# A new order for the main part of a four-layer kernel, and unread products beside the steps of its scan

**Profiler page.** How to read it: one execution, slowest core, us unless ns; L and a number is a source line. 1 busy time by engine, 2 the same in 40 slices (tenths; PEclk the granted TensorE clock), 3 DMA queues, 4 the chain that set the end, 5 groups by cost and what they waited for, 6 DMA issues and landing times. The chain is left out here.

```text
span 3030.4 us, 50406 instructions
## 1 busy us (share of the span) xinstructions
PE 2663.9 (88%) x18092; PEld 1968.6 (65%) x18092; DVE 1787.2 (59%) x4271; ACT 1388.1 (46%) x3588; POOL 878.0 (29%) x1096
## 2 busy tenths in 40 slices
PE   5799999999999999999999999999999974449997
PEld 4577676767676767677777777777767653335443
DVE  3975667666667676667576667575764320005776
ACT  2545455445454554555454454445453312225554
POOL 3540223323232232322232323232321010006676
PEclk9899999999999999999999899999999995559999
DMA  4230101111111111111111111111110010001110
GB/s 190 57 54 3 24 20 34 29 24 34 21 34 27 30 27 27 27 26 28 26 27 26 27 27 30 23 30 23 29 24 10 6 42 0 0 0 38 37 33 23
DMA packets 222419, 90.65 MB, mean 30 GB/s; under 512 B 205280, under 2 KB 212784, under 8 KB 221424
## 3 DMA queue, kind: packets, MB, share of 16 engines
q1 hardware_dynamic: 215728, 67.68, 11.3%
q10 hardware_dynamic: 6464, 19.93, 1.8%
HBM read 27.80 MB, written 9.44 MB: 12 GB/s over the span
## 5 line engine op out<-in xcount | busy, mean ns | idle before, releaser
L1097 PE MATMUL psum<-hT,w_l 128*128 128x256 f32 x2048 | 465.6, 382 | 13.7 <-ACT hT L1433 13.6
L1097 PEld LDWEIGHTS psum<-hT,w_l 128*128 128x128 f32 x2048 | 382.7, 190 | 75.3 <-ACT hT L1433 14.9
L1131 PE MATMUL psum<-w_l 128*128 128x256 f32 x1524 | 382.4, 397 | 7.0 <-ACT work L1557 5.9
L1557 ACT ACTIVATE work<-psum,nbias,qs 128x256 f32<-128x256 f32 x512 | 281.5, 567 | 150.5 <-DVE nbias L1269 147.7
L1131 PEld LDWEIGHTS psum<-w_l 128*128 128x128 f32 x1524 | 287.8, 196 | 67.7 <-issue 18.3
L1573 ACT ACTIVATE work<-psum 128x1024 f32<-128x1024 f32 (+1 forms) x224 | 220.7, 1021 | 241.4 <-PE psum L1029 215.8
L817 POOL TENSOR_TENSOR rstd<-ms,half 128x2 f32<-128x2 f32 (+1 forms) x144 | 101.2, 704 | 629.3 <-DVE ms L1190 483.2
L1266 DVE TENSOR_REDUCE nmax<-psum 128x4 f32<-128x1024 f32 (+1 forms) x192 | 206.5, 1076 | 69.9 <-PE psum L977 69.7
L857 POOL TENSOR_SCALAR work<-work 128x1024 f32<-128x1024 f32 x128 | 136.0, 1062 | 369.2 <-DVE work L1363 345.8
L922 PE MATMUL psum<-hT,w_l 128*128 128x256 f32 x896 | 214.9, 386 | 28.1 <-ACT hT L1433 27.3
L1109 PE MATMUL psum<-w_l,work 128*128 128x256 f32 x1024 | 227.5, 380 | 10.1 <-ACT hT L1433 6.9
(11 more groups left out here) (187 smaller groups left out, 4844.2 us busy)
## 6 DMA issues: line engine op xcount, KB each, us to landing
w_l<-in_w_l ACTq DMA_DIRECT2D x1, 5120.0 KB, 25.6
x_res<-in_x SPq DMA_DIRECT2D x16, 256.0 KB, 2.7
res<-x_res ACTq DMA_DIRECT2D x16, 256.0 KB, 3.3
w_l<-res SPq DMA_DIRECT2D x16, 256.0 KB, 2.8
out<-w_l ACTq DMA_DIRECT2D x16, 256.0 KB, 2.0
w_l<-in_w_l ACTq DMA_DIRECT2D x1, 3072.0 KB, 14.0
work<-work SPq DMA_TRANSPOSE x192, 3.1
w_l<-in_w_l SPq DMA_DIRECT2D x2, 1024.0 KB, 8.4
```

Source lines behind the costliest of these rows:

```text
L1097: mm = eng.matmul(banks.tile(key)[:, h * TOKENS:(h + 1) * TOKENS], w1[:, k, h, m * P:(m + 1) * P], hT[p][:, k, :], start=(k == 0), stop=(k ...
L1131: eng.matmul(psum[:, bank, 0:TOKENS], w[0][:, 0:P], w[0][:, 0:TOKENS], start=True, stop=True)
L1557: ins = eng.activation(e[:, h * TOKENS:(h + 1) * TOKENS], s[:, h, :], ACT.Exp, bias=nbias[:, r, h:h + 1], scale=qs[:, ATTENTIONS.index(a), ...
```

**Old kernel.**

- time, median of 3 runs: 3063.52 us (3044.8 to 3069.33)
- profiled execution: 3032.12 us
- its span, granted clock: 3030.4 us, 0.938
- TensorE busy (PE): 2663.9 us, 88%
- VectorE busy (DVE): 1787.2 us, 59%
- ScalarE busy (ACT): 1388.1 us, 46%
- GpSimd busy (POOL): 878.0 us, 29%
- the scan's steps (L1676): 2500.8 to 2730.0 us

**Task.**

```python
# layer 0: quantised self-attention, quantised cross-attention (16 heads), GEGLU
h1 = _ln(x, ln1_g, ln1_b)
x = _attn(h1, h1, ...) + x
x = _attn(_ln(x, ln2_g, ln2_b), context, ...) + x
a, g = jnp.split(_ln(x, ln3_g, ln3_b) @ ff_w1 + ff_b1, 2, axis=-1)
x = a * jax.nn.gelu(g, approximate=False) @ ff_w2 + ff_b2 + x
# layer 1: the same with rmsnorm, plain softmax attentions (16 heads) and SwiGLU
# layer 2: cross-attention (8 heads), then a scan over the 256 tokens
x = residual + _mha(x, base_n, W_qkv, b_qkv, W_o, b_o)
U = (_layernorm(x, g2, beta2) @ W_in.T + b_in) @ Bmat        # 64 states
def step(s, u_t):
    s = jax.nn.silu(s @ A.T) + u_t
    return (s, s)
_, states = jax.lax.scan(step, 0, U.transpose(1, 0, 2))      # 256 steps, one after the other
x = x + jnp.einsum('tbs,sh->bth', states, Cmat) + mod[:, None, :]
# layer 3: cross-attention (softmax over the queries' axis), residual, layernorm
attn = jax.nn.softmax(jnp.einsum('bihd,bjhd->bijh', q, kk) / 4.0, axis=1)
return layernorm(x + einsum(attn, v) @ Wfc + bfc) * gamma + beta
```

**Modification.** The constants of the plan are changed: the handover between engines (`HOP`) is 0.05 us in place of 0.15, a TensorE task's result is ready 0.15 us after its end (`DRAIN`), and most durations have new values. The choice of the next task is another: the earliest start plus 0.2 us for each sequence number (`AGE`) plus a number for the kind of task, which is a sum of pseudo-random draws of 17 seeds (`NUDGES`; main part only). In the scan, a product of 208 columns into a bank that no one reads follows each step's product (the last bank during the first 32 steps, then the first); the last of the eight input products comes behind step 32; and ScalarE starts when the first of them is done. The diff, cut to its core:

```diff
 LAND = 2.0
-HOP, NEAR, SWITCH = 0.15, 0.2, 1.3
+HOP, DRAIN, SWITCH = 0.05, 0.15, 1.3
+
+AGE = 0.2
+NUDGES = (1966, 18445, 10849, 79328, 24187, 63472, 81082, 92253, 3503, 96880, 66341, 29442, 16408, 2079, 89334, 93030, 84360)
 
...
+def kind_of(task):
+    engine, kind, a, _, _ = task
+    return f"{engine} {kind} {a if a is None or isinstance(a, str) else a.name}"
+
+
+def nudged(kinds, seeds):
+
+    back = dict.fromkeys(sorted(kinds), 0.0)
+    for seed in seeds:
+        x = (seed * 7919 + 12345) % 2147483647
+        few, wide = (0.02, 0.06, 0.2)[seed % 3], (0.2, 0.6, 2.0)[seed // 3 % 3]
+        for k in back:
+            x = x * 48271 % 2147483647
+            y = x * 48271 % 2147483647
+            if x < few * 2147483647:
+                back[k] += (y / 2147483647 - 0.5) * wide
+            x = y
+    return back
+
...
-        self.us, self.after, self.fills, self.lag = {}, {}, {}, {}
+        self.us, self.after, self.fills, self.lag, self.nudges = {}, {}, {}, {}, ()
...
-        self.us[task], self.after[task], self.fills[task], self.lag[task] = us, [t for t in after if t], fills, lag
+        self.us[task], self.after[task], self.fills[task] = us, [t for t in after if t], fills
+        self.lag[task] = DRAIN if engine == "tensor" else lag
         return task
...
+        back = nudged({kind_of(t) for t in self.us}, self.nudges)
+        back = {t: back[kind_of(t)] + AGE * t[4] for t in self.us}
...
                     starts[t] = start + (SWITCH if table_of(t) not in (None, table) else 0.0), spans
-            first = min(start for start, _ in starts.values())
-            t = min((t for t in starts if starts[t][0] <= first + NEAR), key=lambda t: (t[4], at[t]))
+            t = min(starts, key=lambda t: (starts[t][0] + back[t], at[t]))
             start, spans = starts[t]
             ready.remove(t)
...
-            before = [work.add("scalar", "squares", name, 0, p, 1.45, *before)]
-        q = work.add("vector", "moments", name, 0, p, 0.25 if rms else 1.45, *before)
-        q = work.add("pool", "rstd", name, 0, p, 0.7, q)
+            before = [work.add("scalar", "squares", name, 0, p, 0.8, *before)]
+        q = work.add("vector", "moments", name, 0, p, 0.2 if rms else 1.2, *before)
+        q = work.add("pool", "rstd", name, 0, p, 0.8, q)
         used = earlier(p, "tensor", "norm", "lnu", 0) if name == "ln1" else None
...
-                e = work.add("vector", "maxima", a, (u, i), p, 1.4 if a.self_attn else 1.65, s)
-                e = work.add("scalar", "exps", a, (u, i), p, 3.1 if a.self_attn else 0.75, e)
-                e = work.add("vector", "probs", a, (u, i), p, 2.0 if a.self_attn else 1.25, e)
+                e = work.add("vector", "maxima", a, (u, i), p, 1.5 if a.self_attn else 1.55, s)
+                e = work.add("scalar", "exps", a, (u, i), p, 2.25 if a.self_attn else 0.75, e)
+                e = work.add("vector", "probs", a, (u, i), p, 2.05 if a.self_attn else 1.25, e)
...
 PLAN, PLAN3 = plan(), plan3()
+PLAN.nudges = NUDGES
 ORDER, ORDER3 = PLAN.order(), PLAN3.order()
...
+        BESIDE = 208
...
                 eng.wait_ge(drive_in, 16)
                 eng.wait_ge(probs_spread, 1)
-                for c in range(TOKENS // CHUNK):
+                last = TOKENS // CHUNK - 1
+
+                def preload(c):
                     eng.matmul(psum[:, c, :], a_pad[:, :], S[:, :, c * CHUNK:(c + 1) * CHUNK].rearrange("p b t -> p t b"),
                                start=True, stop=True).then_inc(au_done, 1)
+
+                for c in range(last):
+                    preload(c)
                 eng.wait_ge(zeroed, 2)
 
-                def step(n):
+                def step(n, bank):
                     eng.wait_ge(g_ready, n)
                     eng.matmul(z[0:STATE, n, :], a_pad[:, 0:STATE], G[:, :, n], start=False,
                                stop=True, skip_group_check=True).then_inc(ag_done, 1)
 
-                with eng.Fori(0, (TOKENS - 2) // 2) as i:
-                    step(2 * i + 1)
-                    step(2 * i + 2)
+                    eng.matmul(psum[:, bank, 0:BESIDE], w[1][:, 0:P], w[1][:, 0:BESIDE], start=True, stop=True)
+
+
+                with eng.Fori(0, CHUNK // 2) as i:
+                    step(2 * i + 1, last)
+                    step(2 * i + 2, last)
+                preload(last)
+                with eng.Fori(CHUNK // 2, (TOKENS - 2) // 2) as i:
+                    step(2 * i + 1, 0)
+                    step(2 * i + 2, 0)
 
             @block.scalar
             def _(eng):
-                eng.wait_ge(au_done, TOKENS // CHUNK)
+                eng.wait_ge(au_done, 1)
 
                 def step(n):
```

More of the change, by code:

```diff
@@ L239, in norm @@
         if rms:
-            before = [work.add("scalar", "squares", name, 0, p, 1.45, *before)]
-        q = work.add("vector", "moments", name, 0, p, 0.25 if rms else 1.45, *before)
-        q = work.add("pool", "rstd", name, 0, p, 0.7, q)
+            before = [work.add("scalar", "squares", name, 0, p, 0.8, *before)]
+        q = work.add("vector", "moments", name, 0, p, 0.2 if rms else 1.2, *before)
+        q = work.add("pool", "rstd", name, 0, p, 0.8, q)
         used = earlier(p, "tensor", "norm", "lnu", 0) if name == "ln1" else None
-        x = work.add("scalar" if rms else "vector", "normalise", name, 0, p, 0.95, q, used)
+        x = work.add("scalar" if rms else "vector", "normalise", name, 0, p, 1.0 if rms else 0.8, q, used)
         used = earlier(p, "scalar", "store", None, 0) if name == "ln1" else None
-        bias = work.add("pool", "bias", name, 0, p, 1.25, x, used) if name in RESIDUAL_BIAS else None
+        bias = work.add("pool", "bias", name, 0, p, 1.35, x, used) if name in RESIDUAL_BIAS else None
         used = earlier(p, "tensor", "drive", None, 0) if name == "ln1" else None
@@ L249, in norm @@
                      fills=[((name, p), 1, ("scalar", "norm", name, 0, p))])
-        return work.add("scalar", "norm", name, 0, p, 1.05, x), bias
+        return work.add("scalar", "norm", name, 0, p, 0.95, x), bias
     def out(a, p, bias, *o):
@@ L259, in project @@
         if a.quant:
-            full = work.add("scalar", what, a, 0, p, 0.75, full, *before)
+            full = work.add("scalar", what, a, 0, p, 0.85, full, *before)
             return work.add("vector", what, a, 0, p, us, full)
@@ L264, in quantised @@
     def quantised(a, p, hT, bias):
-        q = project(a, p, hT, "vector", "queries", 0.55, earlier(p, "scalar", "store", None, 0) if a is A1 else None)
-        q = work.add("pool", "spread", a, "q", p, 1.05, q)
+        q = project(a, p, hT, "vector", "queries", 0.45, earlier(p, "scalar", "store", None, 0) if a is A1 else None)
+        q = work.add("pool", "spread", a, "q", p, 0.7, q)
         if a.self_attn:
[L268 to L271, removed]
+            k = project(a, p, hT, "vector", "keys", 0.5)
+            v = work.add("pool", "zeros", a, 0, p, 0.5, earlier(p, "tensor", "weigh", CA, (KT - 1, 0)))
+            v = project(a, p, hT, "vector", "values", 1.0, q, v)
+            k = work.add("pool", "spread", a, "k", p, 1.5, k)
         else:
@@ L274, in quantised @@
                          earlier(p, "tensor", "scores", A2, (len(A2.units) - 1, 1)))
-            v = work.add("vector", "values", a, 0, p, 0.35, context[a, "values"], ("tensor", "weigh", A1, 1, p))
+            v = work.add("vector", "values", a, 0, p, 0.45, context[a, "values"], ("tensor", "weigh", A1, 1, p))
         turned, rounds, evacuated, weighed, o = {}, {}, [], None, []
@@ L282, in quantised @@
                              fills=[(("s", a.name, u, i, p), 2, reader)])
-                e = work.add("vector", "maxima", a, (u, i), p, 1.4 if a.self_attn else 1.65, s)
-                e = work.add("scalar", "exps", a, (u, i), p, 3.1 if a.self_attn else 0.75, e)
-                e = work.add("vector", "probs", a, (u, i), p, 2.0 if a.self_attn else 1.25, e)
+                e = work.add("vector", "maxima", a, (u, i), p, 1.5 if a.self_attn else 1.55, s)
+                e = work.add("scalar", "exps", a, (u, i), p, 2.25 if a.self_attn else 0.75, e)
+                e = work.add("vector", "probs", a, (u, i), p, 2.05 if a.self_attn else 1.25, e)
                 if not a.self_attn:
-                    e = work.add("pool", "probs", a, (u, i), p, 1.25, e)
-                e = work.add("pool" if a.self_attn else "vector", "round", a, (u, i), p, 2.25 if a.self_attn else 0.55, e,
+                    e = work.add("pool", "probs", a, (u, i), p, 1.3, e)
+                e = work.add("pool" if a.self_attn else "vector", "round", a, (u, i), p, 2.25 if a.self_attn else 0.65, e,
                              turned.get(2 * u + i - HELD))
@@ L299, in quantised @@
                 evacuated = []
-                o.append(work.add("scalar", "outputs", a, ft, p, 0.5, weighed))
+                o.append(work.add("scalar", "outputs", a, ft, p, 0.55, weighed))
         return out(a, p, bias, *o)
     def soft(a, p, hT, bias):
```

(29 more changed lines are left out.)

**Outcome.** Change in run time: -6.9%.

| | before | after |
|---|---|---|
| time, median of 4 runs each | 3055.61 us (3044.8 to 3069.33) | 2844.64 us (2830.7 to 2860.52) |
| ratio, 95% interval | | 0.9309 (0.9242 to 0.9376) |
| profiled execution | 3032.12 us | 2830.70 us |

What follows compares the result with a forecast made beforehand. TensorE was taken to bound the main part, and a chain of TensorE and ScalarE waits the scan. 3063 - 26 (scan) - 5 (behind it) - 60 (main part's order) = 2972 us, range 2900 to 3045 us.

Steps and rivals of the forecast that it cites:

- The mechanism: Main part: TensorE busy 567 of 600 us, but 762 products (382.4 us) are unread and only fill waits.
- an eighth of the slack, 60 us: Main part: the new order, removing no work, wins an estimated eighth of the slack, 60 us.
- a fifth of 2440 us: Main part: unread products plus 33 us idle of each 600 make about a fifth of 2,440 us usable slack.
- The scan: Scan: extra products raise the clock, so 254 steps each save 0.10 us, 26 us less.
- the unread product was put at 0.41 us: Scan: a 208-column product costs about 0.41 us and fits the 0.52 us TensorE is free per step.
- The input product moved into the scan: Scan: moving this product there is neutral for the time.
- The 5 us behind the scan: Behind the scan: about 5 us less, where the clock before the change has to recover.
- The last part counted as zero: Last part: it gets another order too, counted as zero us.
- The strongest way to a slower time: Scan: clock stays low, steps grow to 1.25 us, 86 us more, total about 3150; slower by over 1%: 0.08.

**Why the time fell by 211 us, and why the prediction of 2972 us missed it.**

The forecast had the direction right and the size wrong: 2972 us with a range of 2900 to 3045, measured 2844.6.

- **The main cause** is the new order of the main part, and in it the priorities by kind of task. By the traces the main part went from 2477.3 to 2278.6 us. With the change intact but the priorities left out, the kernel took 2957.0 us instead of 2844.6, and its main part 2408.4 us: they bring 130 us of about 200 by the traces, and 118 by the medians (the difference of the kernels' median times, less that of the scan and of the last part). The new durations alone, put into the kernel before, gave 2999.0 us against 3053.1, 41 us of main part by the traces (from the mean of three traces of before, 2487.1 us) and 55 by the medians. The step from there to the change without priorities (the choice by start plus age, and the new handovers, which weren't separated) is worth another 33 to 37 us.
- **The mechanism was read rightly**: what looked like a full TensorE had slack that an order could use, unread products above all. TensorE's row was nearly full before (2284 of 2477 us), but 382.4 us of it were products that no one reads. After the change these are 148.2 us, while real products cost 52 us more and the time without any fell by 16 us: -234.2 + 51.6 - 16.1 = -198.7 us. That fewer of these products would do it without a new order was tried: with 275 of the 762 and the same order the kernel took 3138.3 us: the main part's time without any product grew by 157 us, and its real products cost 150 us more at a granted clock of 0.89 in place of 0.98.
- **The step that failed** was the size of the main part's gain, "an eighth of the slack, 60 us". The slack was put at a fifth of 2440 us, some 490; unread products and time without any were 575 us over the whole main part (382.4 + 192.9). The new order leaves 325 us (148.2 + 176.9), so it recovered 250 us of slack, 43% of it, and lost 52 us of that to costlier real products. Nothing in the profile before supported an eighth. What would have told more was at hand in the kernel itself: its own plan falls from 2409 to 2088 us. The plan is no measurement; of those 321 us the chip returned 199. But step by step it returned 0.31 to 0.42 us for each microsecond where the durations in it were changed, and 0.83 to 0.91 where only the priorities were.
- **The costlier real products** were no term of the forecast at all. They are no more work: in one group of attention products of 256 columns (256 records in the trace) every record is 374 ns long before; after the change the median is still 374 ns but the longest is 629, and the group took 43.0 us in place of 31.1. Sixteen of these records start between 1081.1 and 1085.2 us and are 626 to 629 ns long, and the granted clock there was 0.50, the lower level (L1054 is what was L1027):

```profile
L1054 PE MATMUL psum<-work,sel x16: 626/629/629, 1081.1 to 1085.2; 32*77 32x256 f32 x16
...
1080.00:1090.00 10.00, 10.00 (x77) 6.85 (x76) 4.83 (x5) 2.04 (x2) 0.00 (x0) 0.50 0.01 2
```

Cut from 100 us on into stretches of 100 us, the main part has six with a granted clock of 0.90 or 0.91 after the change and two before. TensorE was busy 9.81 of the 10 us from 1060, at a clock of 1.00, and 9.16 of the next 10, in which the clock fell, so no gap of as much as 1 us preceded it. What made the clock fall is open, and so is how much of the 52 us it explains beyond the products looked at.
- **The scan** came out as forecast: 26 us from a step of 0.80 in place of 0.90 us; with the new scan alone in the kernel before, the scan was 27.0 us shorter and the kernel took 3019.5 us. The unread product keeps the granted clock at 1.00 (before, 0.51). One term in it was wrong without harm, which is luck: the unread product was put at 0.41 us, to fit into the 0.52 us that TensorE is free in a step, and its row is 0.62 us long. The step still takes 0.79 to 0.80 us, what it took at the full clock with nothing beside it. The input product moved into the scan was counted as neutral; with it and ScalarE's earlier start the first step came 2.3 us sooner after the start of the scan's part (21.2 us in place of 23.5).
- **The 5 us behind the scan** weren't there: the last part took 300.2 us after a scan at the full clock and 300.0 us after one at half. So TensorE's speed in its first microseconds didn't set its length.
- **The last part counted as zero** was a miss of 25 us the other way: 325.4 us in place of 300.0. With only this part's new order in the kernel before, it took 323.0 us and the kernel 3075.8 us. With the old handovers and the new rule it took 298.8 us, so under the new rule the handovers bring the loss. With it goes a longer wait of GpSimd for VectorE ahead of the normalisation, 55 to 58 us in place of 17 (23 with the old handovers and the new rule), while the plan's length is the same within 1 us. That this wait is the path of the loss is inferred.
- **The strongest way to a slower time** (extra products that don't raise the clock) didn't occur; in the four traces with them the scan ran at 1.00.

The sum as it came out by the traces: about -41 (durations) -37 (rule, handovers) -130 (priorities) -28 (scan) +25 (last part) = -211 us, with the main part before taken as the mean of three traces of it, 2487.1 us. By the medians the first three are -55, -33 and -118, and the sum is -209 us. Each step was measured in one order of adding them; with the old durations and handovers the priorities and the soft preference together bring only 25 to 41 us of main part (that kernel took 2993.7 us, with the new scan).

**What to carry to other kernels.**

An engine that looks full with filler work is not a bound: subtract what no one reads, and the rest of its row is what a better order can win. Where the order comes from a plan with durations, priorities found for one plan don't carry over to another: here they bring 118 to 130 us with the new durations and handovers, and together with the soft preference only 25 to 41 us with the old ones. It is sensible, then, to put the durations right before the priorities are chosen, though a choice made for the old plan wasn't tried. Check each part that shares the plan's constants by itself: here the main part won 199 us and the last one lost 25 us that its plan didn't show.

**What the runs showed of the hardware.**

- A chain of short products and Silus, with TensorE idle about 0.5 us between them, ran at a granted clock of 0.51; a product of 208 columns beside each step took it to 1.00 without delaying a step (0.79 to 0.80 us at the full clock with it and without it). TensorE's busy row in the scan went from 99.3 of 230 us to 200 of 200; before:

```profile
2500.40:2730.40 230.00, 99.30 (x509) 73.42 (x508) 0.00 (x0) 48.41 (x254) 0.00 (x0) 0.51 0.00 0
```

- The same main part took 2477.3 to 2494.2 us in three traces, 0.7% apart, so a difference of that size between single traces of it means nothing.
- In one kernel with the same scan (the change with old durations and handovers) the 254 steps took 214.5 us in place of 203.4, at a granted clock of 1.00. In its timeline every second Silu starts 0.08 us later after its product, and the pair of steps takes 1.68 us in place of 1.59:

```profile
2600.16 0.19 ACT L1727 ACTIVATE w_l<-psum  x1 [0.69 <-PE psum L1708]
...
2600.96 0.19 ACT L1727 ACTIVATE w_l<-psum  x1 [0.61 <-PE psum L1708]
...
2601.84 0.19 ACT L1727 ACTIVATE w_l<-psum  x1 [0.69 <-PE psum L1708]
```

The instructions of the scan are the same; what lies before them differs. The cause is open.
